# An expert layer's down weights, 116 partitions wide: one load or two (112 and 4)

## The edit

The down weights of an expert are loaded by two DMAs in place of one: the first over partitions 0 to 111, the second over partitions 112 to 115. Both add to the same semaphore, so the down product waits for 32 for each use of the buffer in place of 16. What is loaded, into which places, and when the loads may start stay as they were.

```diff
-    KIND, DEEP, LOOP = EHID, 4, 8
+    KIND, DEEP, LOOP, EVEN = EHID, 4, 8, 112
...
             def load_down(e, b):
-                sp.dma_start(wd[:, b], dn[bass.ds(e, 1)].rearrange("e p j d -> (e p) j d")).then_inc(d_in[b], 16)
+                down = dn[bass.ds(e, 1)].rearrange("e p j d -> (e p) j d")
+                for some in (slice(0, EVEN), slice(EVEN, ECHUNK)):
+                    sp.dma_start(wd[some, b], down[some]).then_inc(d_in[b], 16)
...
             def down(e, q, b):
-                pe.wait_ge(d_in[b % DEEP], 16 * uses(q, b))
+                pe.wait_ge(d_in[b % DEEP], 32 * uses(q, b))
```

## The program it belongs to

```python
xb = x[token_buf].reshape(E, CAP, H)                 # E=128, CAP=192, H=192
gu = jnp.einsum('ech,ehf->ecf', xb, W_gate_up)       # [192, 928] for each expert
g, u = jnp.split(gu, 2, axis=-1)
inter = jax.nn.silu(g) * u
yb = jnp.einsum('eci,eih->ech', inter, W_down)       # I=464: the down product
yb = yb * w_buf.reshape(E, CAP, 1)
routed = jnp.zeros((T, H), x.dtype).at[token_buf].add(yb.reshape(E * CAP, H))
```

## The kernel as it stood

| what | value |
|---|---|
| time, median of 3 runs (lowest to highest) | 4401.63 us (4396.07 to 4421.0) |
| the profiled execution's own time | 4419.15 us |
| its span | 4417.5 us |
| mean granted clock of TensorE | 0.966 |
| busy over the span: PE, PEld, DVE, ACT, POOL | 87%, 78%, 67%, 44%, 36% |
| DMA queue of the loads (q1): packets, MB, share of 16 engines | 159474, 272.65, 24.0% |
| in the stretch from 3300 us on: records of the down product (L1354), first and last start | 1952, 3301.7 to 4356.8 us |

### Its profile

The page is one execution under the profiler, slowest core; times in us unless marked ns, Lnnn a source line. Parts: engine busy times, 40 slices in busy tenths (PEclk is TensorE's granted clock), DMA queues, the critical chain, the costliest instruction groups (busy, mean ns, idle before and its releaser), DMA issues. The chain is left out here.

```text
span 4417.5 us, 86996 instructions
## 1 busy us (share of the span) xinstructions
PE 3824.5 (87%) x28984; PEld 3435.9 (78%) x28984; DVE 2953.4 (67%) x8125; ACT 1945.2 (44%) x5925; POOL 1571.7 (36%) x1432
## 2 busy tenths in 40 slices
PE   3777489999999999999999999999957777777873
PEld 2777378888888888888888888888857777777773
DVE  2655367787787777777778778778745555555552
ACT  1333244454454454444444445445434444444441
POOL 1444513333433433333333333333333333333332
PEclk9888799999999999999999999999979999999997
DMA  7778021000000000000000000000056666666766
GB/s 170 181 182 215 23 100 39 21 14 14 12 12 11 11 12 10 11 12 9 9 11 9 10 9 9 10 8 8 6 125 151 159 159 155 155 151 156 164 164 145
DMA packets 233925, 312.85 MB, mean 71 GB/s; under 512 B 76998, under 2 KB 175595, under 8 KB 229138
## 3 DMA queue, kind: packets, MB, share of 16 engines
q1 hardware_dynamic: 159474, 272.65, 24.0%
q0 software_dynamic: 74384, 39.33, 5.1%
HBM read 231.22 MB, written 186.39 MB: 95 GB/s over the span
## 5 line engine op out<-in xcount | busy, mean ns | idle before, releaser
L703 POOL DMA_INDIRECT xdisp<-xrow,slot x768 | 798.1, 1039 | 1224.8 <-DVE slot L1113 994.9
L923 ACT ACTIVATE probT<-PS 99x396 f32<-99x396 f32 x640 | 320.1, 500 | 715.7 <-PE PS L781 715.7
L951 ACT ACTIVATE prob<-PS,nmax 99x197 f32<-99x197 f32 x1280 | 530.7, 423 | 221.9 <-DVE nmax L1140 220.1
L1354 PE MATMUL PS<-e_wd,e_inter 116*96 116x192 f32 x2048 | 385.5, 345 | 187.7 <-DMA e_wd<-in_L_ffn_W_down 187.0
L1354 PEld LDWEIGHTS PS<-e_wd,e_inter 116*96 116x96 f32 x2048 | 338.4, 171 | 216.0 <-DMA e_wd<-in_L_ffn_W_down 210.6
L1140 DVE TENSOR_REDUCE nmax<-PS 99x2 f32<-99x394 f32 x640 | 358.7, 561 | 197.1 <-PE PS L771 188.4
L1418 DVE SCALAR_TENSOR_TENSOR e_w1l<-e_w,e_w1h 128x464 f16<-128x464 f32 x256 | 164.6, 643 | 462.9 <-ACT e_w2hl L1375 461.2
L771 PE MATMUL PS<-kT,qT 128*99 128x198 f32 x2048 | 447.9, 341 | 0.9 <-ACT prob L951 0.9
L731 PE MATMUL PS<-probT,vn 99*32 99x198 f32 x2048 | 439.8, 337 | 3.7 <-ACT probT L923 3.7
L823 PE MATMUL PS<-k_wsd,inter 116*99 116x192 f32 x2048 | 379.6, 329 | 0.6 <-DVE inter L1033 0.6
L771 PEld LDWEIGHTS PS<-kT,qT 128*99 128x99 f32 x2048 | 313.2, 165 | 84.2 <-ACT prob L951 41.8
(11 more groups left out here) (218 smaller groups left out, 9882.1 us busy)
## 6 DMA issues: line engine op xcount, KB each, us to landing
e_w<-in_L_ffn_W_gate_up SPq DMA_DIRECT2D x128, 464.0 KB, 5.3
e_wd<-in_L_ffn_W_down SPq DMA_DIRECT2D x128, 348.0 KB
ximg<-in_x SPq DMA_DIRECT2D x24, 1568.0 KB
xdisp<-empty SPq DMA_DIRECT2D x8, 3852.0 KB, 39.6
e_xb<-xdisp SPq DMA_DIRECT2D x128, 240.8 KB, 14.2
e_w<-in_L_ffn_W_gate_up SPq DMA_DIRECT2D x128, 232.0 KB, 8.7
xdisp<-xrow,slot POOLq DMA_INDIRECT x768
out<-zeros SPq DMA_DIRECT2D x1, 9456.0 KB, 26.8
```

The source lines that it names most:

```text
L703: nc.gpsimd.indirect_dma_start(xdisp[:, :], bass.IndirectOffsetOnAxis(slot[0:rows, p, tile, k:k + 1], 0), xrow[0:rows, p, tile, :], None, ...
L923: return nc.scalar.activation(dst, src, ACT.Copy)
L951: ins = nc.scalar.activation(prob[:, n % 2, tile, 0:TOKENS], tiles(n % 2, ROWS, PADDED, TOKENS)[:, tile, :], ACT.Exp, bias=nmax[:, n % 2, ...
L1354: ins = mm(PS[0:HALF, BY, tile * DIM:(tile + 1) * DIM], inter[:, b % 2, j, s], wd[:, b % DEEP, j, :], start=(j == 0), stop=(j == ECHUNKS - 1))
```

## A guess before measuring

The prediction took the down-weight loads on few DMA engines to set the experts' stage's pace, with TensorE the limit once spread. 4401.6 - 187 (down-weight waits) - 10 (waits behind VectorE) = 4205 us, 8 in 10 between 4165 and 4275 us.

## On the chip

Change in run time: -6.7%.

The changed kernel takes 4114.39 us (median of 4 runs, 4104.88 to 4125.38), against 4411.32 us of the kernel before in the same comparison: a ratio of 0.9328, 95% interval 0.9285 to 0.9372. The profiled execution took 4114.66 us, its span 4113.1 us, 304.4 us less than the span of before.

A forecast was written before the change was run, and what follows sets the result against it.

The forecast's parts named there:

- The read of the bottleneck: Experts' stage: the 116-partition down-weight load runs on 4 DMA engines while twelve idle; spread evenly, TensorE becomes the limit.
- the stretches of three tenths and 86 to 90 GB/s: Short windows of the experts' stage: 4 to 5 of 16 engines carry one 356,352 B load, taking 4.0 us.
- the small second DMA: Load of the remaining 4 partitions, 12 KB: an estimated 0.1 us and one more issue on SyncE, off the path.
- One premise: Down-weight loads are asked for three experts earlier, so a late queue is short of throughput, not latency; SyncE off the path.
- The rival: Slow 768 B rows on all engines; split mends nothing, extra DMA costs 0.2 us an expert: 4427 us; slower given 0.03.
- the sum: Whole kernel: 4401.6 us less 187 of TensorE's down-weight waits and 10 of its waits behind VectorE gives 4205 us.
- those behind VectorE: TensorE's 39.9 us of waits behind VectorE, itself late behind the up weights: about a quarter, 10 us, goes.
- A smaller step: Experts' stage: DMA work if evenly spread is 0.65 x 8.65 = 5.6 us an expert, below TensorE's 6.7 us.

## Afterwards

### Why the time fell, and by more than predicted

**The main cause.** The load of 116 partitions ran on 4 of the 16 DMA engines and held up the loads behind it; with 112 partitions it runs on all, and the experts' stage goes from 1103.3 to 816.8 us. ScalarE's wait for the up weights, which share the queue, went from 443.5 to 88.4 us with it. That the partitions decide, and not the number of DMAs, three runs show: cut into 58 and 58, the load moved 37 to 48 GB/s in its slow stretches (2 engines) and the kernel took 4886 us; cut into 95 and 21, it moved mostly 95 to 110 GB/s (5 engines) and took 4313 us; one load of 112 alone, the last 4 left out, took 4103 us, as good as the changed kernel. With 4 engines it was 86 to 92 GB/s, so each engine moved some 18 to 24 GB/s in all three.

The packets of the loads' queue bear these counts out exactly. Before there were 159,474. Here are, in this order, the loads of 112 and 4, of 58 and 58, of 95 and 21, and the kernel before with the down weights loaded only into each buffer's first use:

```profile
q1 hardware_dynamic: 161522, 272.65, 29.2%
```

```profile
q1 hardware_dynamic: 159474, 272.65, 20.2%
```

```profile
q1 hardware_dynamic: 160498, 272.65, 25.0%
```

```profile
q1 hardware_dynamic: 101442, 228.46, 20.8%
```

The last leaves out 124 loads and 58,032 packets, 468 for a load; 464 of them are its rows of 768 B (116 x 4), and 4 are more. If these are one from each engine that takes part, the load ran on 4. By that count 112 and 4 add 16 + 4 - 4 = 16 packets for each of 128 experts, 58 and 58 add 2 + 2 - 4 = 0, and 95 and 21 add 5 + 7 - 4 = 8: that is 2,048, 0 and 1,024 more than before, just what the rows show. That an engine adds one packet is inferred from these counts. Which engines of the 16 a load went to, no trace here shows.

The Trainium skill's page DMA: Bandwidth & Descriptors (Why a DMA increments its semaphore by 16 and not by 1) gives the number of engines as the largest up to 16 that divides the slowest dimension of both source and destination, and puts such a load on the lowest-numbered engines. By it 116, 58, 95 and 112 give 4, 2, 5 and 16, and the rates, packets and times here agree; that both loads of 58 seem to have shared one pair agrees with its second half.

**The read of the bottleneck was right.** The prediction took the stretches of three tenths and 86 to 90 GB/s for few engines rather than slow rows, forecast that TensorE would stop waiting for the down weights and become the limit, and that the small second DMA would not matter. The 187.0 us of that wait went to nothing. Without any down loads after the first four the kernel took 4107 us, no better than the changed one beyond the measurement, which bears out that TensorE is the limit. The prediction put these stretches "just while TensorE waits", but in its two slow lines (3516 to 3518 us) TensorE is busy for 0.75 and 1.00; the wait lies in the two microseconds ahead of them, where it is busy for 0.02 and 0.00:

```profile
3514.00:3515.00 1.00, 0.02 (x1) 0.00 (x0) 0.99 (x2) 0.49 (x1) 1.00 (x1) 1.00 0.35 61
3515.00:3516.00 1.00, 0.00 (x0) 0.00 (x0) 0.64 (x2) 0.00 (x0) 0.69 (x2) 1.00 0.32 89
```

**One premise did not hold in time.** The prediction argued from loads that were asked for three experts earlier, with SyncE not on the path. Three is their order in the program. In time, a load of the down weights was issued before the change 14.0 us (median of 100 experts, loads and products matched in their order) ahead of its product, 1.6 experts. SyncE waited there for free buffers only 21.5 us in all (3300 to 4360 us), but the issue of the tokens' load held it for 6.5 us at the median. First before, then after (min/median/max in ns):

```profile
L1283 SPq DMA_DIRECT2D e_xb<-xdisp x128: 335/6516/11387, 3228.4 to 4313.0; - x128
```

```profile
L1283 SPq DMA_DIRECT2D e_xb<-xdisp x128: 322/328/2538, 3218.7 to 4010.0; - x128
```

After, it is the issues of the down loads that hold SyncE, but for 1.3 us at the median (6.1 at most), and the same lead is 21.0 us, 3.3 experts. So SyncE's issue was a part of the delay, held up, as far as these rows tell, by the slow queue; that the queue was short of throughput stays right.

**The rival was wrong.** Had slow 768 B rows on all engines set the pace, the time would have been 4427 us; the same rows on 16 engines cost TensorE no wait. The 0.2 us that the rival put on a second DMA stands in no row: without the small DMA the time was 11 us less, 0.09 us an expert, and the intervals overlap.

**The step that failed is the size of the gain: the sum counted waits alone.** To come to 4205 us the prediction took 197 us off the time, 187 of TensorE's waits for the down weights and 10 of those behind VectorE, and left TensorE's busy matmul time, 0.78 x 8.65 = 6.7 us an expert, as it was. Measured, the stage gave back 286.5 us and an expert takes 6.38 us. Two terms were too small. Matmul idle time fell from 1103.3 - 868.7 = 234.6 to 816.8 - 800.1 = 16.7 us, that is by 217.9 us, not 197: the waits behind VectorE fell from 39.9 to 13.5 us, by 26.4 and not 10. And the busy time itself, a change that the sum put at nothing, fell from 868.7 to 800.1 us, by 68.6 us, though the kernel makes the same matmuls. The sum did not even reach the prediction's own 6.7 us: it leaves 8.65 - 197 / 128 = 7.1 us an expert, where 6.7 would have given 4401.6 - 128 x (8.65 - 6.7) = 4152 us.

That busy time held two things that are not work. One is the clock. The granted clock of the stage was 0.98 before and is 1.00 after. The groups of the down product show where: the weight loads, 163 ns at the median, took up to 285 ns before and at most 165 ns after. First the kernel before, then after (columns: min/median/max in ns, first and last start):

```profile
L1354 PEld LDWEIGHTS PS<-e_wd,e_inter x2048: 158/163/285, 3253.4 to 4356.8; 116*96 116x96 f32 x187
```

```profile
L1356 PEld LDWEIGHTS PS<-e_wd,e_inter x2048: 159/163/165, 3235.7 to 4052.4; 116*96 116x96 f32 x187
```

All weight loads of the stage together went from 813.3 to 788.0 us, so an estimated 25 us of the 68.6 are the clock's. The other is the end of each run of matmuls: a matmul of the up product is shown as 0.25 us but the next starts 0.08 us after it, so at each stop of the stream the last one counts about 0.16 us that a running stream would have filled.

```profile
3501.12 0.25 PE L1320 MATMUL PS<-e_x2lh,e_w2hl 128*116 128x192 f16 x1
...
3501.21 0.25 PE L1320 MATMUL PS<-e_x1h,e_w1h 128*116 128x192 f16 x1
...
3501.29 0.25 PE L1320 MATMUL PS<-e_x1l,e_w1h 128*116 128x192 f16 x1
```

Before, the stream stopped at least 119 times for the down weights and 84 times behind VectorE, after 24 times behind VectorE: 179 stops fewer, an estimated 179 x 0.16 = 29 us of the 43 that the clock leaves. The kernel with loads of 95 and 21 partitions bears out that the rest goes with the stops: it has 116 + 83 of them, 175 more than the changed kernel, and its matmul busy time of 847.9 us is 47.8 us above, of which its weight loads (798.8 us) explain 10.8. The 37.0 us left are 0.21 us a stop, against 43 / 179 = 0.24 us here. Why a stop counts more than 0.16 us stays open.

The weight loads' own row gave the better floor and stood beside the one that was used: busy for 146.30 of 200 us, 0.73 x 8.65 = 6.3 us an expert, which gives 4401.6 - 128 x (8.65 - 6.33) = 4105 us against 4114 measured. The Trainium skill's page Perfetto Trace Analysis (Identifying the Most-Contended Engine) warns that matmul busy time is no good measure of how close a kernel is to its limit, and names the busy share of the weight loads among the better ones; this case agrees, with 6.7 against 6.3 us and 6.38 measured. Its reason, that pipelined instructions look smaller in the trace, is not what is seen here: the matmul row was the larger one, 868.7 against 813.3 us before.

**A smaller step missed too.** The prediction reckoned 5.6 us of DMA work an expert if evenly spread, from a share of 0.65. After, the share is 1.05 of 6.38 us, 6.7 us. So the share was no fixed amount of work: the same bytes took more of it. Nor did it set the time: without the down loads the share is 0.64, and the stage only 14 us shorter (802.8 against 816.8 us).

Open is a difference of 9.7 us ahead of the stage, in code that the change doesn't touch; single runs of the kernel before lie up to 29 us apart.

### What to carry to other kernels

Look at the DMA rate in short windows: a plateau at three tenths of the peak (90 of 309 GB/s) with three tenths of the engines busy, while loads come late, can mean that a load's partition count lets it use few engines. Here a cut at the largest multiple of 16, with the rest sent apart, gained 297 us, while a cut at the middle made it 483 us worse. And to price the end of a TensorE wait, use the weight loads' busy time at full clock as the floor: here the matmuls' busy time carried also the ends of interrupted runs and a slower clock that came with the waits.

### What the runs showed that was not expected

A queue whose packets fill the 16 engines by the profile was not the limit: after the change the share is 1.05 over the stage and the time from a load's issue to its landing went for the up weights from 7.4 us (median) before to 14.4 us, yet TensorE's weight loads stood still for only 28.8 of 816.8 us. SyncE runs further ahead: the first load of an expert's up weights is issued 17.3 us (median) before ScalarE first reads it, against 9.4 us before the change. So loads spend longer in the queue and TensorE hardly waits.

The clock went down with the waits. With two loads of 58 partitions the mean granted clock of the stage was 0.78, against 0.98 before and 1.00 after, and the median weight load of the down product took 283 ns in place of 163:

```profile
L1356 PEld LDWEIGHTS PS<-e_wd,e_inter x2048: 159/283/286, 3259.3 to 4823.5; 116*96 116x96 f32 x187
```

There TensorE had waited before 124 of 128 down products, 3.7 us each (456.7 us in all). Waits of 1.6 us (187.0 us in 119) before the change had left the clock at 0.98.
